# A hybrid attention kernel on eight cores: twelve attention steps, one order per engine, and expert biases from transposed gates

**Trace summary.** One profiled execution on the slowest core, in us unless ns is written; L12 is line 12 of the kernel. 1 busy time (PEld: TensorE's weight loads), 2 busy tenths in 40 slices (PEclk: granted clock), 3 DMA queues, 4 the chain that ended last, 5 costly groups with the idle time before them and its releaser, 6 DMA issues.

```text
span 227.1 us, 4185 instructions; the slowest of 8 cores (222.8 to 227.1 us)
## 1 busy us (share of the span) xinstructions
PE 188.6 (83%) x1502; PEld 92.7 (41%) x1510; DVE 165.5 (73%) x327; ACT 129.7 (57%) x317; POOL 86.2 (38%) x198
## 2 busy tenths in 40 slices
PE   7673877776989889988999799898889989977880
PEld 7542323322334332232433233444355467864530
DVE  4786878985998999999998216267998993343366
ACT  5156003653667588799798888757419846512140
POOL 7789173813356621661631632641301222001100
PEclk9999558796999999999999999999999999999997
DMA  5739322011000000000000000000000000000000
GB/s 128 158 128 229 93 83 73 12 40 28 1 2 3 2 3 0 5 0 0 6 1 3 2 0 3 1 3 0 1 0 0 0 0 3 0 1 3 0 0 23
DMA packets 8340, 5.91 MB, mean 26 GB/s; under 512 B 2488, under 2 KB 7744, under 8 KB 8320
## 3 DMA queue, kind: packets, MB, share of 16 engines
q1 hardware_dynamic: 7120, 4.53, 7.7%
q0 software_dynamic: 672, 0.86, 1.5%
q10 hardware_dynamic: 528, 0.26, 0.5%
HBM read 2.27 MB, written 0.13 MB: 11 GB/s over the span
## 4 chain that ended last, share of the span: by engine, by line
PE 48%; DVE 30%; POOL 7%; issue 5%; ACT 4%; DMA 3%; POOLq 0%; DVEq 0%; ACTq 0%
DVE NP L1286 12%; PE ps L941 11%; DVE NM L1286 7%; PE ps L921 6%; PE ps L894 5%; PE ps L1019 5%; DVE arena L1456 3%; PE ps L965 3%; PE ps L958 3%; ACT E L720 2%; PE ps L1084 2%; DMA X<-x 2%; DMA Qop<-arena 2%; PE ps L844 2%; DVE st L1225 2%
## 5 line engine op out<-in xcount | busy, mean ns | idle before, releaser
L720 ACT ACTIVATE E<-ps 128x512 f32<-128x512 f32 (+2 forms) x160 | 80.0, 554 | 42.7 <-PE ps L921 40.6
L1286 DVE TENSOR_REDUCE NP<-ps 128x2 f32<-128x1024 f32 (+3 forms) x56 | 61.0, 1142 | 3.9 <-PE ps L894 2.8
L894 PE MATMUL ps<-Kop,Qop 64*128 64x512 bf16 (+3 forms) x192 | 32.5, 358 | 11.8 <-DMA Qop<-arena 3.5
L941 PE MATMUL ps<-E,Vu 128*32 128x512 f32 (+3 forms) x384 | 41.5, 511 | 0.1
L921 PE MATMUL ps<-Qop,Kop 64*128 64x512 bf16 (+3 forms) x192 | 29.8, 334 | 5.1 <-ACT E L720 4.2
L1286 DVE TENSOR_REDUCE NM<-ps 128x2 f32<-128x1024 f32 (+3 forms) x24 | 24.1, 1044 | 6.2 <-PE ps L901 6.1
L575 POOL TENSOR_SCALAR_AFFINE_SELECT E<-E 128x512 f32<-128x512 f32 x32 | 20.3, 638 | 21.1 <-ACT E L720 20.4
L801 ACT ACTIVATE arena<-ps,WG 128x128 f32<-128x128 f32 x72 | 19.8, 384 | 6.3 <-PE ps L1019 3.3
L894 PEld LDWEIGHTS ps<-Kop,Qop 64*128 64x128 bf16 x192 | 9.7, 96 | 27.7 <-DVE NP L1286 11.6
L502 POOL TENSOR_SCALAR ve<-mv 128x2 f32<-128x2 f32 (+1 forms) x10 | 2.0, 196 | 49.5 <-DVE mv L1228 49.4
L921 PEld LDWEIGHTS ps<-Qop,Kop 64*128 64x128 bf16 x192 | 8.3, 94 | 29.6 <-ACT E L720 27.0
(11 more groups left out here) (170 smaller groups left out, 260.8 us busy)
## 6 DMA issues: line engine op xcount, KB each, us to landing
Kop<-arena SPq DMA_DIRECT2D x12, 96.0 KB, 2.9
Qop<-arena POOLq DMA_DIRECT2D x6, 96.0 KB, 3.7
Qop<-arena SPq DMA_DIRECT2D x6, 96.0 KB, 2.3
w<-b_w SPq DMA_DIRECT2D x2, 256.0 KB, 3.7
ew<-f_ew SPq DMA_DIRECT2D x1, 512.0 KB, 7.4
Kop<-arena SPq DMA_DIRECT2D x12, 32.0 KB, 3.6
X<-x SPq DMA_DIRECT2D x1, 256.0 KB, 4.0
X<-x ACTq DMA_DIRECT2D x1, 256.0 KB, 4.7
```

Of the source, the lines that this page charges most:

```text
L720: act.activation(dst, src.rearrange("p (x q) -> p x q", x=len(heads)), ACT.Exp, scale=SCORE_SCALE).then_inc(s_exp, 1)
L894: last = pe.matmul(ps[:, first + h, j * width:(j + 1) * width], Qop[r, i // GT, PAIR * pair + x, i % GT * P:(i % GT + 1) * P], Kop[r, k0 / ...
L941: last = pe.matmul(ps[col:col + 32, PV_BANK, W5 - width:W5], Vu[:, PAIR * STEPS[s][0] + x, kt, :], E[:, row % ESLOTS, 2 * x + h, W5 - widt ...
L1286: dve.tensor_reduce(to[:, :, heads[0]:heads[-1] + 1, i % GT], ps[:, first:first + 2, 0:len(heads) * (k1 - k0)].rearrange("p h (x w) -> p h ...
```

**Old kernel.**

- time, median of 3: 231.94 us (230.09 to 250.14)
- profiled execution, span of the slowest core: 227.1 us (cores: 222.8 to 227.1)
- TensorE (PE) busy: 188.6 us, 83%
- VectorE (DVE) busy: 165.5 us, 73%
- ScalarE (ACT) busy: 129.7 us, 57%
- GpSimd (POOL) busy: 86.2 us, 38%
- chain that ended last: PE 48%, DVE 30%, POOL 7%, issue 5%

**Task.**

```python
x = x + differential_attention(layernorm(x))    # causal, 8 heads x 2 maps of width 8
x = x + top1_experts(layernorm(x))              # 8 experts of 128x128
x = x + linear_attention_ffn(layernorm(x))      # 2 heads of 64, 128 features, then a 512 wide FFN
x = x + top1_experts(layernorm(x))              # the same weights again
# x: (2, 1024, 128) float32

def differential_attention(x):
    q, k, v = x @ Wq.T, x @ Wk.T, x @ Wv.T      # q, k: 16 heads of 8; v: 8 heads of 16
    attn = softmax(q @ k.T * hd ** -0.5 + causal)
    w = attn[:, :, 0] - lam * attn[:, :, 1]
    o = w @ v
    o = o * rsqrt(mean(o * o) + 1e-5) * (1 - LAMBDA_INIT)
    return o @ Wo.T

def top1_experts(x):
    probs = softmax(x @ router_w + router_b)
    idx, gate = argmax(probs), max(probs)
    return gate * (x @ expert_w[idx] + expert_b[idx])

def linear_attention_ffn(x):
    q, k, v = heads(x @ Wq) * s, heads(x @ Wk) * s, heads(x @ Wv)
    qp, kp = phi(q), phi(k)                     # exp(z - max z) / sqrt(128) + 1e-6
    a = causal_sum(qp, kp, v) / (causal_sum(qp, kp, 1) + 1e-6)
    h = layernorm(x + a @ Wo, gamma, beta, eps=1e6)
    return relu(h @ W1 + b1) @ W2 + b2
```

**Change tried.** The input is rotated per core so that its own tiles always come last, and rows of -1.6e38 in the key operand hide the tiles that the rotation put ahead of the first; the picking of tiles goes. The attention has 12 steps: per pair of heads the tiles 0 to 3, then 6 and 7, then 4 and 5. Each engine has an order string of its own. The first expert layer runs for six tiles and then two; its biases are one product of the transposed gates with a block matrix of biases, added to X at once, in place of a bias matmul per tile and bank. The outputs are turned back by transposes, with lambda applied when they are stored. The first query operands are loaded over three queues. The fillers of the expert stage are gone; some are put ahead of early waits. In each order string the letters stand as in the kernel before; small letters are the late tiles' and the linear attention's work.

```diff
...
-ISSUE = (
-    "AAAAAAAAATAAAA",
-    "BABABABABTBAAAPA",
-    "BAABPTBAABABPABPA",
-    "BHBAPTBAAPBAPABPABAPA",
-    "BAPABPABHBTPAABPABPA",
-    "BHBAPBAPABABHBAPBAABPBAABPABPTBAABPBAA",
-    "BPBAPBAPABABAPBAABPBAABABPBTABHABPBAA",
-    "BPABPBAABPABAPBABAPBAABPBHBTBDBPB",
-    "BPBPBPBPPBWBPBNPBHBPBPBXBBPBRCPPPH")
-DD_AT, WO_AT, X_AT, ROUTER_AT = 3, 3, 4, 4
-COPY_AT, COPYX_AT, GATE_AT = 2, 4, 4
-SCALE_D, RES_D, NORM_AT, GATE_D = 1, 2, 3, 4
-T_P, KV_P = (9, 12, 16, 18), (10, 14, 17, 20)
-PR_P, ST_P = (12, 17, 18, 21, 21), (20, 21, 21, 20, 22, 22)
-COPY_A, SCALE_A, EXP_A = (9, 12, 16, 19), (10, 14, 16, 20), (13, 17, 20, 21, 21)
-STATS_D, NORM_D = (4, 9, 13, 16), (6, 9, 14, 17)
-VA_D, RM_D = (9, 12, 16, 18), (11, 16, 18, 20, 21)
-LAST_POS = 24
-WEIGH_D = 0
...
+STEPS = [(0, 0, 4), (1, 0, 4), (2, 0, 4), (3, 0, 4),
+         (0, 6, 8), (1, 6, 8), (2, 6, 8), (3, 6, 8),
+         (0, 4, 6), (1, 4, 6), (2, 4, 6), (3, 4, 6)]
+OUTS = [(k,) for k in range(len(STEPS))]
+SLOT = (2, 3, 4, 5, 0, 1, 6, 7)
+FIRST_TILES, LAST_TILES = (2, 8), (0, 2)
+MOE_TILES = (6, 7, 2, 3, 4, 5, 0, 1)
+LA_ORDER = (3, None, 1, 2, 0)
...
+PE_ORDER = (
+    "AAAAAAATAABAABAABBAATBAAPBAABABAPBAPAPTBABAPBABAPHTBAABBPBAPBAABHBAPABPBTPPABAPABPABHBAPBAPBAAPP",
+    "ABPTBABHAPABPBABABAABPPTPBABAPBAPABPBPABPABAPABPPBHPTBAAPPBAPBPPABHABABPPABPHBTABPABPPBAABPPBAPB",
+    "ATPBHABPABPPAPABABPAPABDBTPBAAPBPWBPHBPPBTPBPBHPBPBXBPBPRBHBPPBPPPgPbHyydwyyyxtrkfyfgytkbfytkfss",
+    "sqtakfqassss")
+DVE_ORDER = (
+    "AAAAAAATAAAAAAAATAAAAAAAATAAAAHTAAAAAHAATSAAAAHSAAAAATAHAAAAAATAAASAAAAAHSTASAAAHAAASHTAAAAAASTH",
+    "AASAAAAADTAAWHTNHXSRHSCSgbHLywyvnmyuroyocvymgyubovmyuyovmuaoa")
+ACT_ORDER = (
+    "BBBBBBBBBBOBBBBBBBBOBBBBOBBBBBOBBBBBBBBBOBBBBBBBBOBBBBBBBOBBBBBBBBOBBBBBBOBBBBBOBBBBBBBOBCBBOeed",
+    "eeeeextkeefceefeetkeeetkffqtkqf")
+POOL_ORDER = (
+    "TMTMMTMMMTMHMMMTMMMMZHMMHTMMZTMZHMTHMHMTZZHMTMHZMZMZTMMTWHMMHZHMMZZHwvvvfffvffff",)
+EARLY_GROUPS = 8
+BUSY_START = 16
+BUSY_COPY, BUSY_LOADS = 5, 8
 BUSY_EARLY = 1
-BUSY_LATER, BUSY_T, BUSY_LATER_X = 13, 3, 2
-BUSY_P = (4, 2, 5, 1, 0, 2, 2, 0)
 BUSY_NORM2, BUSY_HT, BUSY_OWN, BUSY_OWN_X = 10, 0, 6, 3
...
+CLEAR_ROW = TERMS + 1
...
-OPERAND_BOUND = 4.0e18
-MASKED = -3.0e38
+OPERAND_BOUND = 2.0e18
+MASKED = -1.6e38
+TWO_MASKED, TWO_ONE_BITS = 0xFEF1FEF1, 0x3F803F80
...
+RING, RESULTS, SUMS = 2, 4, 2
+VECTOR_HALVES = ()
+BY_OUTPUT = False
...
-STEPS = [(pair, half) for half in (1, 0) for pair in range(NPAIR)]
-LAST = len(STEPS) - 1
-STEP_TILES = {0: range(GT, TB), 1: range(GT)}
...
-    for kt in range(keys):
-        width = min(W5, P * (keys - kt))
+for s, (_, lo, hi) in enumerate(STEPS):
+    for kt in range(hi):
+        width = P * (hi - max(kt, lo))
...
+        WT = sb("WT", [FG * NE, 2, P])
+        EB = sb("EB", [FG * NE, FG, D])
...
-            sp.dma_start(X[:, 0:GT, :], xv[:, 0:GT, :]).then_inc(s_x[0], 16)
-            for i, w in enumerate((wqT_d, wkT_d, wvT_d, woT_d)):
+            sp.dma_start(X[:, SLOT[0]:SLOT[GT - 1] + 1, :], xv[:, 0:GT, :]).then_inc(s_x[0], 16)
+            for t in range(GT, TB, 2):
+                sp.dma_start(X[:, SLOT[t]:SLOT[t] + 2, :], xv[:, t:t + 2, :]).then_inc(s_x[1], 16)
+            for i, w in ((2, wvT_d), (3, woT_d)):
                 sp.dma_start(wT[:, i, :], w).then_inc(s_w, 16)
+            for n in range(NG):
+                sp.wait_ge(s_clear[n], 2)
+                sp.dma_start(Kop[CLEAR_ROW:P:HALF, n, :, :].bitcast(fp32),
+                             pick_d[:, TB + n * (W5 // 2):TB + (n + 1) * (W5 // 2)].rearrange("o (h c) -> o h c", h=1
+                                                                       ).broadcast_to([2, HEADS, W5 // 2])).then_inc(s_keys, 16)
+                sp.dma_start(Qop[CLEAR_ROW:P:HALF, n, :, :].bitcast(fp32),
+                             pick_d[:, TB + S // 2:TB + S // 2 + W5 // 2].rearrange("o (h c) -> o h c", h=1
+                                                                       ).broadcast_to([2, HEADS, W5 // 2])).then_inc(s_keys, 16)
+            sp.dma_start(before[:, :], pick_d[:, 0:TB].broadcast_to([P, TB])).then_inc(s_w2, 16)
...
-            for later in range(2):
-                for part in range(PARTS):
-                    pool.wait_ge(s_cut[0][0], (2, 4, 5)[part])
-                    load_operands(pool, 0, 0, part, later, s_ldq[0][later])
+            pool.wait_ge(s_cut[0][0], 2)
+            load_operands(pool, 0, 0, 0, 0, s_ldq[0][0])
+            for part in range(PARTS):
+                pool.wait_ge(s_cut[0][0], (2, 4, 5)[part])
+                load_operands(pool, 0, 0, part, 1, s_ldq[0][1])
...
+            for i, w in ((1, wkT_d), (0, wqT_d)):
+                act.dma_start(wT[:, i, :], w).then_inc(s_w, 16)
...
+            for part in (1, 2):
+                act.wait_ge(s_clear[0], 2)
+                act.wait_ge(s_cut[0][0], (2, 4, 5)[part])
+                load_operands(act, 0, 0, part, 0, s_ldqa)
...
+                act.activation(OT[:, k % 2, c0:c1], ps[:, PV_BANK, c0:c1], ACT.Copy, scale=gain[:, 2:3]).then_inc(s_pve, 1)
...
+                    for _ in range(BUSY_COPY):
+                        pe.matmul(ps[:, 7, 0:P], ident[:, :], ident[:, :], start=True, stop=True)
...
+                    pe.wait_ge(s_keys, 16 * 2 * NG)
+                    for qk in (1, 0):
+                        pe.wait_ge(s_cut[1][qk], 1)
+                    for _ in range(BUSY_LOADS):
+                        pe.matmul(ps[:, B_BANKS[1], 0:P], ident[:, :], ident[:, :], start=True, stop=True)
...
+                if n < EARLY_GROUPS:
+                    keep_busy(B_BANKS[1], BUSY_EARLY)
                 first = buffer("A", n)
-                if n < EARLY_GROUPS:
-                    keep_busy(first, BUSY_EARLY)
...
-                    pe.wait_ge(s_m[s], 16)
+                    pe.wait_ge(s_m[s], 16 if len(tiles_in(s)) == GT else 16 * PAIR)
...
-                for q in range(GT):
-                    last = pe.matmul(ps[:, bank, q * 2 * PAIR * (VD + 1):(q + 1) * 2 * PAIR * (VD + 1)],
-                                     OT[:, k % 2, q * P:(q + 1) * P], pick[:, :], start=True, stop=True)
+                at = out_tiles(k)[0] % GT
+                for q in range(len(out_tiles(k))):
+                    last = pe.transpose(ps[:, bank, q * P:(q + 1) * P], OT[:, k % 2, (at + q) * P:(at + q + 1) * P], ident[:, :])
...
+            def transpose_gates(g):
+                tiles = GROUP_TILES[g]
+                pe.wait_ge(ffn[0]["w"], g + 1)
+                if g == 0:
                     pe.wait_ge(s_ring, len(RING_AT))
+                else:
+                    wait_weighed(pe, FG - 1, 0)
+                pe.transpose(ps[0:len(tiles) * NE, GATE_BANK, 0:P],
+                             WG[:, slots_of(tiles), :].rearrange("p t e -> p (t e)"), ident[:, :]).then_inc(s_wt, 1)
...
+            def gated_biases(g):
+                tiles = GROUP_TILES[g]
+                rows = len(tiles) * NE
+                if g == 0:
+                    pe.wait_ge(s_w2, 16 * 13)
+                    pe.wait_ge(s_ebs, 16 * FG)
+                pe.wait_ge(s_wte, g + 1)
+                for j in range(len(tiles)):
+                    last = pe.matmul(slot(GATE_BANK, FG)[:, j * P:(j + 1) * P], WT[0:rows, g, :], EB[0:rows, j, :],
+                                     start=True, stop=True)
+                last.then_inc(s_eb, 1)
...
+            def multiply_experts(n):
+                t = MOE_TILES[n]
+                if n == 0:
+                    pe.wait_ge(s_ring, len(RING_AT))
+                    pe.wait_ge(s_w2, 16 * 13)
+                if n in (1, TB - 1):
+                    pe.wait_ge(s_bx, 1 if n == 1 else 2)
+                if t < FIRST_TILES[0]:
+                    pe.wait_ge(ffn[0]["xte"], 1)
                 for b in range(2):
-                    pe.matmul(ps[:, first + b, :], ones3[:, :], eb[:, b * W5:(b + 1) * W5], start=True, stop=False)
-            def experts(k, n, banks=range(2)):
-                t, first = MOE[k][2] + n, 2 * (n % RING)
-                for b in banks:
-                    pe.matmul(ps[:, first + b, :], FXT[:, t * P:(t + 1) * P],
+                    if n >= RING:
+                        wait_weighed(pe, n - RING, b)
+                    pe.matmul(ps[:, 2 * (n % RING) + b, :], FXT[:, t * P:(t + 1) * P],
+                              ew[:, b * EH:(b + 1) * EH, :].rearrange("p e d -> p (e d)"), start=True, stop=True
+                              ).then_inc(s_y, 1)
...
-                        if n == X_AT:
-                            keep_busy(7, BUSY_LATER)
-                            head_x(0, 1, MOE[0][3][1])
-                            keep_busy(7, BUSY_T)
-                        if n == ROUTER_AT:
-                            keep_busy(7, BUSY_LATER_X)
-                            head_router(0, 1, MOE[0][4][1])
...
+            def add_biases(g):
+                r = slots_of(GROUP_TILES[g])
+                dve.wait_ge(s_eb, g + 1)
```

(109 more changed lines are left out.)

1059 lines of the change are left out of this document (527 added, 532 removed).

**After the run.** The kernel now needs 3.1% more time.

The changed kernel is slower. Its runs took 242.6 us in the median (235.11 to 251.95, four runs), those of the kernel before beside them 231.01 us, and the ratio is 1.0307 (95% interval 1.0218 to 1.0396); two of the four runs of the changed kernel were disturbed, and the ratio leaves them out. The forecast was 217 us.

What follows compares the result with a forecast made beforehand. TensorE was taken to bound the kernel almost from end to end. Gains of 1.5 + 3.3 + 8.5 + 1.5, about 15 us off 231.9, gave 217 us, range 210 to 226 us.

Steps and rivals of the forecast that it cites:

- their 8.0 us of TensorE time: Expert stage: the fillers' 8.0 us of TensorE time go and count as a gain, within the minus 8.5 us.
- minus 8.5 us: Expert layer and linear attention: fillers and bias matmuls go, gates and VectorE work shrink; from 50.5 to 42 us.
- 1.5 us off because the first operands go over three queues: Kernel start: loading over three queues shortens the 3.5 us wait for the first operands by about 1.5 us.
- The bias matmuls, predicted at minus 4.8 us: Expert stage: the bias matmuls' 4.8 us go, counted within the minus 8.5 us.
- TensorE is busy for 46.8 of 50.5 us there, so what it loses in work the stage loses in time: Expert layer and linear attention: TensorE, busy 46.8 of 50.5 us, taken as the bound behind the minus 8.5 us.
- Attention, predicted at minus 3.3 us: Attention: 12 us of TensorE's idle time filled, against 8.7 us of costs, net minus 3.3 us.
- The narrow output matmuls: Attention: cutting upper-half steps in two makes output matmuls narrower, costing 6.7 us for the four pairs of heads.
- TensorE's idle time, from which 12 us were to come: Between 21.3 and 147.5 us: an order per engine fills some 16 us of idle time, credited with 12 us.
- The step that VectorE limits only the first part: Whole kernel: VectorE limits only the first part, at granted clock 0.70; TensorE bounds it almost end to end.
- The tail, predicted at minus 1.5 us,: Tail: features of the queries and masked scores are done ahead of it, minus 1.5 us.
- The scenario named for the other side: Attention 12 us slower, expert stage losing 5 us as the clock drops without fillers: 234 us; no chance of its own.

**Why the prediction was wrong.**

**Main cause of the measured 3% loss: the change took out the 34 filler matmuls of the expert stage, and TensorE's clock fell there to 1.2 GHz.** The prediction counted their 8.0 us of TensorE time as a gain. Taken out of the kernel before, with nothing else changed, they moved the time from 229.03 to 238.18 us, 9 us slower, more than the whole change lost (3.1%, 7.1 us). With 25 fillers put back into the changed kernel, its first operands repaired, the time fell from 240.24 to 232.91 us. On the core that set the changed kernel's time, the stage of experts and linear attention took 53.9 us at a granted clock of 0.87, where every core before took 49.8 or 49.9 at 1.00: 4.1 of the 6.5 us by which its span is the longer one. Cores that kept 1.00 with the fillers back took 50.5 or 50.6 us, so some 3.3 of the 4.1 go with the clock and 0.8 are left at the full clock. In the mean of the cores the stage's part is smaller, 2.3 of 5.7 us. The row that misled was the groups' row of the fillers, 31 recorded matmuls with 8.0 us busy: it says how long they ran, not what the engine would have done in their place, which is to wait. With the fillers out, TensorE waited once for 4.5 us for a tile from VectorE, and the next 10 us were granted 0.54; with them in, the same stretch was granted 1.00. The stage, from the first expert product to the last state product, grew from 49.8 to 56.2 us in the mean of the cores by their removal alone; the prediction gave this stage minus 8.5 us, with their 8.0 as its largest term.

**A second cause, the late first operands.** The prediction took 1.5 us off because the first operands go over three queues. The first score came 2.3 us later instead (22.5 against 20.2 us in the mean of the cores, up to 25.0 on one). More loads stand first in SyncE's queue (those of the key masks above all), so the 512 KB of expert weights are issued 1.7 us ahead of the first key operands instead of 3.8, and the vectors for lambda come behind as well. With the lambda vectors ahead of the weights and the three large weights behind the first key operands the first score came at 19.6 us. How late it came otherwise varied: 23.3 to 24.9 us in the mean of the cores in other executions with the changed kernel's order of loads. This step failed because only the wait ahead of the first score was read from the profile, not the list of what the queues would carry ahead of it.

**Neither repair alone made the kernel faster.** Only the slowest core sets the time. With the fillers put back and the start left late the kernel took 238.53 us, since three cores that started late ended last (the last one 236.6 us); with the start repaired and no fillers 240.24 us, since one core stayed at the half clock and ended at 238.5 us while the others ended at 225.7 to 230.9. With both repaired it took 232.91 us, ratio 1.0104. That explains the slowest core; with the fillers alone the mean of the eight spans did not fall either (231.3 against 230.8 us), and the first score was 0.8 us later in that execution, at 23.3 us.

**The bias matmuls, predicted at minus 4.8 us.** Leaving them out of the kernel before gave 1.4 us (ratio 0.9939, 0.9901 to 0.9976); on the four cores that kept the full clock it gave 2.2 us, 1.6 in the stage and 0.6 ahead of it. The step "TensorE is busy for 46.8 of 50.5 us there, so what it loses in work the stage loses in time" is the one that failed. Of these 46.8 us 8.0 were fillers. Without them 38.8 us of work are left in 50.5, and the stage is a chain of hand-overs between TensorE, ScalarE and VectorE, in which TensorE has slack. The changed kernel shows it too: its TensorE was busy for 39.85 us of the same 50.5, at a lower clock, and the stage was longer, 52.1 us. The new path that adds the biases, with which the kernel had 1.0307, costs 1.0 us at the hand-over to the experts. With the path left out the ratio was 1.0305, in runs with a later start and a lower clock, so its price within the stage stays open.

**Attention, predicted at minus 3.3 us, gave 0.** The narrow output matmuls cost 3.6 us (41.5 to 45.1 us for all of them) where 6.7 were forecast: a row of 256 columns measured 0.63 us, not the 0.69 read from the kernel before. But the order per engine did not fill TensorE's idle time, from which 12 us were to come: between 21.3 and 147.5 us it was idle for 16.1 us before and 19.1 after, on the slowest core of each. VectorE rose from 98.9 to 107.0 us in the same stretch, and attention took 125.7 and 125.8 us. The step that VectorE limits only the first part did not hold: between 50 and 147.5 us VectorE's row maxima were the largest single part of the chain that ended last before, 28.8% of that stretch, where TensorE was taken for the bound. After, they are 12.5%, but ScalarE's exponentials rose from 5.5% to 10.8% and the time without a visible wait from 6.2% to 12.2%, so one limit gave way to others. Part of the idle time lies in the first 29 us, where ScalarE spent 7.4 us on issuing ten loads before its exponential for lambda. What else holds it was not tried.

**The tail, predicted at minus 1.5 us,** gave 0.4 (28.6 to 28.2 us).

**The scenario named for the other side** was 234 us with a clock drop where fillers went, 5 us lost in the expert stage. Its mechanism in that stage is the one that happened. The stage lost 6.4 us in the kernel before without its fillers, and 2.3 in the changed kernel, in the mean of the cores; the 12 us that the scenario adds in attention did not come. It was held for the unlikely end, though the profile showed a granted clock of 1.00 in a stage full of fillers and 0.70 in the first 29 us of attention, where TensorE was busy for 23.0.

**Left open:** the last 1.0% with both causes repaired. In the mean of the cores that kernel still has 1.4 us more at the hand-over from attention to experts (2.2 us against 0.8) and 2.8 us more in the stage (52.6 against 49.8), where six of the eight cores fell to the half clock for some 7 us in spite of the fillers. Open is also the clock between 30 and 40 us, 0.56 in the mean of the cores after against 0.75 before, which no run isolated.

**What to carry to other kernels.**

Ask of each filler matmul what TensorE would do in its place: if it would wait, the filler is free, and removing it gains nothing and may cost the clock for a stretch far longer than the wait (here 8.0 us of fillers removed, 9 us lost). Subtract fillers from TensorE's busy time before calling it the bound; then try to remove real work alone, as the bias matmuls here (4.8 us busy, 1.4 us gained). And before a load is moved or added, write down each queue's list up to the first operand that an engine waits for; when a repair of one cause changes nothing, look at which core ended last and why before dropping the theory.

**What the runs showed of the hardware that was not expected.**

- The clock's cost is uneven between cores that do the same work. In the run with early operands and no fillers core 6 had a clock of 0.879 and ended at 238.5 us, core 4 had 0.937 and ended at 225.7. The mean of the eight spans of that execution was 229.9 us, 0.9 less than in the changed kernel, so one core's fall made its time, and such a core was there in each of the four runs. With fillers the spans lay between 225.7 and 231.5 us.
- The same waits do not bring the same clock. With early operands and fillers TensorE of core 2 and of core 0 waited alike behind the second group of gates, 1.3 us for a normalised tile and 0.6 us for ScalarE. Core 2 then ran at 0.50 for some 7 us, and core 0 stayed at 1.00.
- The half clock outlasts the wait that brings it on. On core 6 of the changed kernel TensorE did nothing from 172 to 174 us, and was granted 0.50 from 176 to 188 us, though it was busy without a gap from 180 on; only then did it rise:

```profile
186.00:188.00 2.00, 2.00 (x3) 0.50 0.02 4
188.00:190.00 2.00, 0.95 (x3) 0.74 0.00 0
190.00:192.00 2.00, 1.69 (x11) 1.00 0.00 0
```

- With large weights issued right ahead of them, small operand loads landed late by very different amounts on cores with the same program: first scores between 20.7 and 25.0 us in the changed kernel, and between 19.4 and 20.1 us with the weights behind. With the fillers added to that order one core had its first score at 22.1 us, so the late ones are rarer and not gone; there TensorE waited for no operand load for longer than 0.2 us.
